# FFN weight scaling and casting moved to ScalarE, bursts of zero products on TensorE, and new orders on all engines

## The edit

Three things change. `clip_weight` made three passes over each weight on VectorE: multiply by the scale and take the minimum with 1, take the maximum with -1 into int16, cast to bf16. Now ScalarE multiplies by the scale in place (`scale_raw`), VectorE takes minimum and maximum in one pass into int16 (`clip_weight`), and ScalarE casts to bf16 (`cast_weight`). TensorE gets 20 calls of `keep_warm`, each four products of 512 columns of a tile of zeros, into a bank that nobody reads: four of them ahead of the first product, two between the products of slot 19, and fourteen in the last part of its list. And the lists of calls of all engines are in a new order (nearly all of the diff's 4,000 lines).

```diff
+            def keep_warm(i, b):
+
+                pe.wait_ge(S["still_set"], 1)
+                for _ in range(4):
+                    mm(bank[b][:, :], still[:, 0:1].to_broadcast([P, P]), still[:, 0:1].to_broadcast([P, 512]), start=True, stop=True)
 
             def embed_high(t, b):
 
@@ -825,7 +832,7 @@
...
-            embed_high(6, 7)
+            keep_warm(0, 0)
+            keep_warm(1, 1)
+            keep_warm(3, 2)
+            embed_direct(0, 3)
+            keep_warm(2, 4)
+            embed_direct(1, 5)
+            embed_direct(2, 6)
+            embed_high(3, 7)
+            embed_low(3, 7)
+            embed_high(4, 0)
+            embed_low(4, 0)
+            embed_high(5, 1)
+            embed_low(5, 1)
+            turn_ln1(0, 2)
+            turn_ln1(1, 4)
             pe.wait_ge(S["h_ready"], 1)
-            turn_ln1(1, 0)
...
             def up(t, half, b_gate, b_up):
...
-                    pe.wait_ge(S["clipped"], 4)
+                    pe.wait_ge(S["weight_cast"], 2)
...
+            def scale_raw(j):
+
+                act.wait_ge(S["scaled"], 3 * j + 3)
+                act.activation(w_raw[j], w_raw[j], ACT.Copy, scale=w_scale[:, j:j + 1]).then_inc(S["raw_scaled"], 1)
+
+            def cast_weight(j):
+
+                dst = (w_up[:, :, 0:INNER], w_up[:, :, INNER:], w_dn[:, :, :].rearrange("p c e -> p (c e)"))
+                act.wait_ge(S["raw_free"], j + 1)
+                cl = w_cl if j == 2 else w_cl.rearrange("p (k c) -> p k c", k=2)
+                act.copy(dst[j], cl).then_inc(S["weight_cast"], 1)
+
...
-                    act.wait_ge(S["clipped"], 6)
+                    act.wait_ge(S["weight_cast"], 3)
...
+            def fill_still():
+
+                dve.memset(still[:, :], 0.0).then_inc(S["still_set"], 1)
 
...
-            def clip_weight(j, step):
-
-                dst = (w_up[:, :, 0:INNER], w_up[:, :, INNER:], w_dn[:, :, :].rearrange("p c e -> p (c e)"))
-                if step == 0:
-                    dve.wait_ge(S["scaled"], 3 * j + 3)
-                    ts(w_raw[j], w_raw[j], w_scale[:, j:j + 1], 1.0, ALU.mult, ALU.min).then_inc(S["clipped"], 1)
-                elif step == 1:
-                    dve.wait_ge(S["clipped"], 2 * j + 1)
-                    free(dve, S["clipped"], 2 * j)
-                    ts(w_cl, w_raw[j], -1.0, None, ALU.max).then_inc(S["raw_free"], 1)
-                else:
-                    dve.wait_ge(S["raw_free"], j + 1)
-                    cl = w_cl if j == 2 else w_cl.rearrange("p (k c) -> p k c", k=2)
-                    dve.tensor_copy(dst[j], cl).then_inc(S["clipped"], 1)
+            def clip_weight(j):
+
+                dve.wait_ge(S["raw_scaled"], j + 1)
+                free(dve, S["weight_cast"], j)
+                ts(w_cl, w_raw[j], 1.0, -1.0, ALU.min, ALU.max).then_inc(S["raw_free"], 1)
 
```

The order of the loads on SyncE, at its beginning:

```diff
@@ -409,34 +410,33 @@
 
             load_tok(0)
             load_first(0)
+            load_first(1)
             load_tok(1)
-            load_first(1)
+            load_first(2)
             load_tok(2)
-            load_first(2)
             load_x(1)
+            load_x(2)
             load_bias_tok()
-            load_x(2)
             load_x(3)
             load_x(4)
+            load_qkv()
             load_x(5)
-            load_weight(0)
             load_x(6)
             load_x(7)
+            load_comp()
             load_x(8)
-            load_qkv()
             load_x(9)
-            load_weight(1)
+            load_proj()
+            load_weight(0)
             load_x(10)
             load_x(11)
-            load_comp()
-            load_proj()
             spread_part(1, True)
+            load_x(12)
+            load_weight(1)
             spread_part(0, False)
-            load_x(12)
+            load_x(13)
             spread_part(0, True)
-            load_x(13)
             spread_part(1, False)
-            load_weight(2)
```

The end of TensorE's list:

```diff
+            up(23, 0, 0, 2)
             pe.wait_ge(S["sg_ready"], 45)
+            keep_warm(4, 6)
+            pe.wait_ge(S["prod_ready"], 45)
+            up(23, 1, 3, 7)
+            down(19, 6)
             pe.wait_ge(S["sg_ready"], 46)
-            up(23, 1, 6, 5)
-            pe.wait_ge(S["prod_ready"], 45)
             turn_z(24, 4)
-            down(19, 7)
+            pe.wait_ge(S["sg_ready"], 47)
+            pe.wait_ge(S["prod_ready"], 46)
+            up(24, 0, 0, 5)
             pe.wait_ge(S["dn_read"], 19)
-            pe.wait_ge(S["sg_ready"], 47)
-            up(24, 0, 3, 2)
-            pe.wait_ge(S["prod_ready"], 46)
+            keep_warm(7, 1)
+            pe.wait_ge(S["prod_ready"], 47)
             pe.wait_ge(S["sg_ready"], 48)
-            up(24, 1, 1, 6)
+            up(24, 1, 2, 3)
+            down(20, 4)
             pe.wait_ge(S["dn_read"], 20)
-            down(20, 7)
-            down(21, 4)
-            pe.wait_ge(S["prod_ready"], 47)
-            down(22, 0)
+            keep_warm(6, 6)
             pe.wait_ge(S["prod_ready"], 48)
-            down(23, 5)
+            keep_warm(19, 7)
+            keep_warm(18, 1)
             pe.wait_ge(S["sg_ready"], 49)
-            down(24, 3)
+            down(21, 0)
+            pe.wait_ge(S["sg_ready"], 50)
+            keep_warm(14, 2)
+            pe.wait_ge(S["prod_ready"], 49)
+            down(22, 5)
+            keep_warm(5, 6)
+            pe.wait_ge(S["dn_read"], 21)
+            down(23, 4)
+            pe.wait_ge(S["prod_ready"], 50)
+            keep_warm(15, 3)
+            down(24, 7)
+            keep_warm(8, 1)
 
```

More of the change, by code:

```diff
@@ new lines, in _ @@
+            embed_high(9, 0)
+            pe.wait_ge(S["rest_ready"], 1)
+            compress(0, 1)
+            embed_low(8, 5)
+            pe.wait_ge(S["h_ready"], 8)
+            project_qk(2, 6)
+            embed_low(9, 0)
+            project_global(0, 4)
+            pe.wait_ge(S["rest_ready"], 2)
+            embed_high(10, 2)
+            embed_high(11, 7)
+            pe.wait_ge(S["v_ready"], 1)
+            setup(3)
+            turn_ln1(7, 1)
+            pe.wait_ge(S["h_ready"], 9)
@@ new lines, in _ @@
+            embed_high(13, 2)
+            pe.wait_ge(S["v_ready"], 2)
+            score(0, 0, 4)
+            pe.wait_ge(S["h_ready"], 12)
+            score(0, 1, 7)
+            pe.wait_ge(S["ln1t_ready"], 8)
+            score(0, 2, 1)
+            pe.wait_ge(S["ln1t_ready"], 9)
+            score(0, 3, 5)
+            pe.wait_ge(S["rest_ready"], 4)
+            turn_ln1(9, 3)
+            pe.wait_ge(S["gv_ready"], 1)
+            score(0, 4, 6)
+            pe.wait_ge(S["s_read"], 1)
+            weight_total(1, 4)
@@ new lines, in _ @@
+            embed_low(12, 0)
+            pe.wait_ge(S["s_read"], 2)
+            score(0, 5, 7)
+            project_qk(4, 3)
+            pe.wait_ge(S["s_read"], 3)
+            score(1, 0, 1)
+            pe.wait_ge(S["s_read"], 4)
+            score(1, 1, 5)
+            pe.wait_ge(S["s_read"], 5)
+            turn_shifts(0, 6)
+            pe.wait_ge(S["s_read"], 6)
+            score(2, 0, 7)
+            pe.wait_ge(S["s_read"], 7)
+            score(2, 1, 1)
+            pe.wait_ge(S["h_ready"], 13)
@@ new lines, in _ @@
+            score(2, 2, 0)
+            pe.wait_ge(S["s_read"], 8)
+            score(2, 3, 5)
+            pe.wait_ge(S["sh_read"], 1)
+            score(2, 4, 6)
+            pe.wait_ge(S["s_read"], 9)
+            turn_shifts(1, 7)
+            embed_low(13, 2)
+            pe.wait_ge(S["s_read"], 10)
+            score(2, 5, 1)
+            pe.wait_ge(S["sh_read"], 2)
+            embed_high(14, 7)
+            pe.wait_ge(S["s_read"], 11)
+            scores_t(0, 0, 0)
+            pe.wait_ge(S["s_read"], 12)
@@ new lines, in _ @@
+            weigh(0, 3)
+            pe.wait_ge(S["ln1t_ready"], 11)
+            weigh(1, 1)
+            pe.wait_ge(S["sh_read"], 3)
+            project_v(2, 2)
+            weight_total(2, 0)
+            pe.wait_ge(S["ln1t_ready"], 12)
+            turn_out(0, 4)
+            score(3, 0, 5)
+            scores_t(2, 0, 3)
+            pe.wait_ge(S["rest_ready"], 6)
+            score(3, 1, 6)
+            pe.wait_ge(S["scaled"], 7)
+            scores_t(2, 1, 0)
+            pe.wait_ge(S["ot_ready"], 2)
@@ new lines, in _ @@
+            scores_t(2, 2, 1)
+            pe.wait_ge(S["ao_ready"], 1)
+            score(3, 2, 4)
+            pe.wait_ge(S["exp_ready"], 11)
+            scores_t(2, 3, 3)
+            pe.wait_ge(S["s_read"], 15)
+            score(3, 3, 5)
+            pe.wait_ge(S["exp_ready"], 12)
+            scores_t(2, 4, 0)
+            pe.wait_ge(S["s_read"], 16)
+            turn_out(1, 6)
+            pe.wait_ge(S["exp_ready"], 13)
+            score(3, 4, 1)
+            pe.wait_ge(S["s_read"], 17)
@@ new lines, in _ @@
+            pe.wait_ge(S["aot_ready"], 2)
+            turn_heads(2, 5)
+            pe.wait_ge(S["s_read"], 25)
+            project_out(0, 6)
+            pe.wait_ge(S["sh_read"], 4)
+            scores_t(3, 0, 2)
```

(267 more changed lines are left out.)

2777 lines of the change are left out of this document (1220 added, 1557 removed).

## What the kernel has to compute

```python
def _weight_quant(w):
    scale = 1.0 / jnp.clip(jnp.mean(jnp.abs(w)), 1e-05)
    wq = jnp.clip(jnp.round(w * scale), -1.0, 1.0) / scale
    return w + jax.lax.stop_gradient(wq - w)
def _act_quant(x):
    scale = 127.0 / jnp.clip(jnp.max(jnp.abs(x), axis=-1, keepdims=True), 1e-05)
    xq = jnp.clip(jnp.round(x * scale), -128.0, 127.0) / scale
    return x + jax.lax.stop_gradient(xq - x)
def _bitlinear(x, w):
    return jnp.einsum('bsi,oi->bso', _act_quant(x), _weight_quant(w))
def _L0_ffn_ref(x, w_gate, w_up, w_down):
    gate = jax.nn.silu(_bitlinear(x, w_gate))
    up = _bitlinear(x, w_up)
    return _bitlinear(gate * up, w_down)

# x: (128, 3, 224, 224), patches of 16x16 embedded to 256 features, 196 tokens an image
h = _L0_tok_ref(x, L0_tok_W, L0_tok_b)                       # patches @ W.T + b
h = h + _L0_attn_ref(_layernorm(h), ...)                     # causal attention: 8 local heads, 8 heads over
                                                             # tokens compressed 4 to 1, and a gate between them
h = h + _L0_ffn_ref(_layernorm(h), w_gate, w_up, w_down)     # 256 -> 1024 -> 256, ternary weights
return h
```

## Where the time went without the edit

| | before |
|---|---|
| median of 3 runs (range) | 344.48 us (342.14 to 362.57) |
| profiled execution | 342.75 us; slowest core's span 341.0 us |
| spans of the eight cores | 338.2 to 341.0 us |
| mean granted TensorE clock, by core | 0.966 to 0.976 |
| PE / PEld busy | 301.7 us (88%) / 231.0 us (68%) |
| DVE / ACT / POOL busy | 265.8 (78%) / 242.5 (71%) / 228.7 us (67%) |
| HBM | 15.02 MB read, 3.21 MB written |

### One profiled run, no edit

The page is one execution under the profiler, slowest core; times in us unless marked ns, Lnnn a source line. Parts: engine busy times, 40 slices in busy tenths (PEclk is TensorE's granted clock), DMA queues, the critical chain, the costliest instruction groups (busy, mean ns, idle before and its releaser), DMA issues. The chain is left out here.

```text
span 341.0 us, 9111 instructions; the slowest of 8 cores (338.2 to 341.0 us)
## 1 busy us (share of the span) xinstructions
PE 301.7 (88%) x3070; PEld 231.0 (68%) x3070; DVE 265.8 (78%) x706; ACT 242.5 (71%) x494; POOL 228.7 (67%) x459
## 2 busy tenths in 40 slices
PE   3999997799899999998999999999999998782954
PEld 1788886688688578686886777888666775440433
DVE  0456893696688999797789998766999998799790
ACT  2227752128376999999888879875779899896772
POOL 6036999588878485498878668687737718377223
PEclk9999999799999999999999999999999999797897
DMA  6589796833932452159553862263362232223252
GB/s 170 168 275 285 221 202 165 161 46 111 159 62 68 119 117 69 27 130 158 123 64 91 127 129 68 33 121 89 80 121 50 50 47 49 40 55 62 77 124 86
DMA packets 57744, 37.53 MB, mean 110 GB/s; under 512 B 37106, under 2 KB 53858, under 8 KB 57314
## 3 DMA queue, kind: packets, MB, share of 16 engines
q1 hardware_dynamic: 57698, 36.95, 49.8%
HBM read 15.02 MB, written 3.21 MB: 53 GB/s over the span
## 5 line engine op out<-in xcount | busy, mean ns | idle before, releaser
L2615 DVE TENSOR_REDUCE nmax<-bank 68x2 f32<-68x392 f32 (+2 forms) x104 | 59.0, 590 | 7.4 <-PE bank L708 4.4
L833 PE MATMUL bank<-w_up,zt 128*128 128x512 bf16 (+1 forms) x200 | 51.7, 396 | 4.3 <-ACT zt L2031 3.4
L1976 ACT ACTIVATE pt<-bank 128x392 f32<-128x392 f32 (+2 forms) x112 | 46.7, 472 | 8.3 <-PE bank L748 5.3
L2042 ACT ACTIVATE sg<-bank,au 128x512 f32<-128x512 f32 (+1 forms) x50 | 33.3, 688 | 8.8 <-PE bank L833 8.3
L2489 DVE TENSOR_TENSOR prod<-bank,sg 128x512 f32<-128x512 f32 (+1 forms) x50 | 33.5, 682 | 4.8 <-ACT sg L2042 4.6
L3331 POOL TENSOR_SCALAR_AFFINE_SELECT pt<-pt 128x1024 f32<-128x1024 f32 (+1 forms) x32 | 29.3, 930 | 9.8 <-ACT pt L1976 9.6
L833 PEld LDWEIGHTS bank<-w_up,zt 128*128 128x128 bf16 (+1 forms) x200 | 18.5, 101 | 24.9 <-issue 4.9
L3347 POOL TENSOR_TENSOR x_lo<-xt,x_hi 128x768 fp32r<-128x768 f32 (+1 forms) x18 | 33.0, 1833 | 3.2 <-ACT x_hi L1888 3.2
L610 PE MATMUL bank<-w_hi,x_hi 128*128 128x256 f32 (+1 forms) x132 | 34.8, 299 | 0.0
L3373 POOL TENSOR_TENSOR res<-res,h 128x256 f32<-128x256 f32 (+1 forms) x25 | 18.5, 745 | 22.9 <-ACT res L2061 22.9
L613 PE MATMUL bank<-w_lo,x_hi 128*128 128x256 f32 (+1 forms) x132 | 33.2, 287 | 0.0
(11 more groups left out here) (168 smaller groups left out, 865.0 us busy)
## 6 DMA issues: line engine op xcount, KB each, us to landing
xt<-in_x SPq DMA_DIRECT2D x23, 384.0 KB, 5.5
ks<-part SPq DMA_DIRECT2D x48, 98.0 KB, 3.7
qs<-part SPq DMA_DIRECT2D x48, 98.0 KB, 3.3
out<-res SPq DMA_DIRECT2D x24, 128.0 KB, 1.9
gqs<-gpart SPq DMA_DIRECT2D x24, 49.0 KB, 2.3
gks<-gpart SPq DMA_DIRECT2D x24, 49.0 KB, 2.6
prod<-in_ffn_gate SPq DMA_DIRECT2D x1, 1024.0 KB, 7.5
pr_room<-in_ffn_up SPq DMA_DIRECT2D x1, 1024.0 KB, 8.8
```

What stands on the lines that cost most here:

```text
L833: m = mm(bank[b][0:n, :], zt[:, t % 2, k, 0:n], w_up[:, k, c:c + HALF], start=(k == 0), stop=(k == 1))
L1976: act.activation(dst, src, ACT.Exp, scale=HD ** -0.5).then_inc(S["exp_ready"], 1)
L2042: act.activation(sg[0:n, half, :], bank[b][0:n, :], ACT.Silu, scale=au[0:n, s, 0, i:i + 1]).then_inc(S["sg_ready"], 1)
L2615: dve.tensor_reduce(o, i, AX_X, ALU.max, negate=True).then_inc(S["s_read"], 1)
```

## Measured

Run time went down by 1.5%.

The kernel after takes 338.64 us (median of 20 runs, 336.8 to 342.29), the kernel before 344.13 us (median of 20, most of them 342.1 to 345.8). The ratio is 0.9853, with a 95% interval of 0.9835 to 0.9871: 1.5% faster, about 5 us.

The account below looks back on a forecast made before the run. The prediction took TensorE to bound the middle of the kernel, with time to gain only from its gaps and slow clock. Terms of 1.5, 1, 1.5 and 1.5 us sum to 5.5 off 344.5: 339 us, range 332 to 345.

Parts of the forecast that it names:

- the loads' term: At the start: earlier x loads and later weight loads may give another 1 us, the first gap being mostly transfer waits.
- The weights' term: Mostly 40 to 130 us: 7 us off VectorE, 12 us onto ScalarE, worth about 1.5 us as TensorE has few gaps.
- The step on the first bursts: First 20 us: zero products cannot help there, since the clock is 1.00 already.
- The late bursts' term: Tail: zero products raise the 0.79 clock; nearly 4 us less busy time, about 1.5 us on the chain ending last.
- The tail order's term: Tail: the new order of the work there may give 1.5 us more.
- The strongest way to the other side: ScalarE's 12 us of new passes delay exponentials at 100 to 130 us, bursts block tail products: kernel ends at 347 us.

## Review

### Why the prediction came out at the right time, and which of its steps did not hold

The measured 338.64 us lies beside the forecast of 339 us, within its range of 332 to 345 us. But the forecast summed five terms: 1.5 us for the weight passes, 1 us for the loads, nothing for the zero products at the start, 1.5 us for those in the tail, and 1.5 us for the tail's new order. The first and the last were too small, the loads' term did not show, and the nothing for the start rested on a wrong reading. That their sum came out is partly luck.

**The main cause: the weight work that left VectorE.** Put into the orders of before by itself, it took the kernel from 343.69 to 340.66 us, a ratio of 0.9935 (0.9894 to 0.9975), where the whole change has 0.9853; it moved the last local attention product 3.5 us forward, and the mean span of the cores fell by 3.4 us of the whole change's 5.2. So it is about half of the gain or somewhat more. With the nine old passes put back into the new kernel, the three of a weight one behind the other, it took 350.6 us in place of 338.64 us, slower than before the change (ratio 1.0216): the new orders depend on the new weight work. The late bursts add about 0.5%. All orders and loads together add about 0.3% to the weight work (0.9902 without any burst, against 0.9935; these intervals overlap, so the size of that share is not settled), and no run has the orders without the weight work and without the bursts.

**Why a pass on VectorE costs so much: GpSimd is held up beside it.** Means of the eight cores: the nine passes take VectorE 12.1 us in the kernel before, and the operations of GpSimd that run beside them take 6.6 us longer in sum than the median of the same operations. With the three passes that are left (3.8 us) this excess is 3.1 us in the orders of before and 1.9 us in the kernel after; with the nine put back there it is 5.9 us. Beside VectorE's sums of the weights, 2.3 us each, it is nothing. TensorE waits for GpSimd's results: between 40 and 130 us for 4.2 us before, 2.5 us with the weight work alone changed, 1.4 us after, and 6.0 us with the old passes put back.

**The weights' term was too small, because it left out the clock.** The prediction took the shift between engines to be worth about 1.5 us, by TensorE's gaps between 60 and 130 us. Measured it is about 3 us by the medians, and 2.2 us by the ratio, with an interval from 0.9 to 3.6 us. With the weight work alone changed, TensorE's idle time between 40 and 100 us fell from 4.9 to 3.1 us, mean of the cores, which is about what the prediction had. But its granted clock rose as well, from 0.92 to 0.97 between 40 and 60 us and from 0.94 to 0.98 between 60 and 80 us, and that is an estimated 1.5 us more (stretch times the missing share). The prediction priced the slow clock of the tail and not this one. With the old passes put back the same two parts are the loss: 4.7 us of idle time and 5.2 us of clock between 40 and 130 us, of 10.1 us at the last attention product; the clock between 100 and 130 us was 0.89 on the slowest core, where it was 1.00. The sizes of the passes were about right: VectorE lost 8.3 us of them where the prediction had 7, and ScalarE took 11.8 us where it had 12.

**The loads' term did not show, and the runs point the other way.** The prediction gave 1 us to loading x earlier and the weights later. No run moved the loads alone. But the weights now arrive when the transfers of queries, keys and x are thick (the DMA share between 40 and 60 us was 0.71 to 1.04 by core). VectorE, which before never waited for the down weight, waited 0.5 to 3.1 us for it, TensorE had a gap of 0.9 to 3.6 us near 70 us, and its clock was below 1.00 between 60 and 80 us on six cores. With nearly all of that weight's transfer left out, both waits vanished on all cores and the mean span fell by another 3 us, from 334.1 to 331.0 us; that is a bound on what the transfer costs, not the price of its new place. Nor did the earlier x loads close the first gap: the first product with split inputs came 1 us earlier (15.9 against 17.0 us, mean of the cores), and without the four bursts at the start not at all (17.0 us).

**The step on the first bursts rested on a wrong reading, though its forecast of no gain held.** The prediction said that the clock is 1.00 already in the first 20 us, so that zero products cannot help there. The row does say 1.00, but the first four products of 128x256 took 2.07 us in the kernel before and 1.02 us behind the bursts:

```profile
4.72 2.07 PE L599 MATMUL bank<-pt,xt 128*128 128x256 f32 x4 [4.72 <-DMA xt<-in_x]
```

```profile
5.64 1.02 PE L600 MATMUL bank<-pt,xt 128*128 128x256 f32 x4
```

The 36 first products took 12.4 us before and 8.6 us after. At twice the time the array ran at the lower of its two levels, 1.2 GHz, and the record did not show it. The Trainium skill, "TensorE: Matmul & The Clock Gate", section "What's actually happening", states that the slow clock is the default and activity releases it; by that rule the durations in the trace agree, and the trace of the clock does not. The same page of the Trainium skill warns of that record in its "HAM trace caveats" under "Seeing it yourself". Still the kernel gained nothing from the bursts at the start: without them it had a ratio of 0.981 (0.9769 to 0.9851). Their lead was 1 us at the first product with split inputs and 0.4 us at the first local attention product. The stand near 70 us, which was longer with them in the profiled executions (2.3 us of idle time against 1.6 between 60 and 80 us, and a clock of 0.88 against 0.96), then took more than that. What they are worth without this stand is open.

**The late bursts' term was right in mechanism, and its size lies within what was measured.** The forecast was 1.5 us. (The 13.4 us of idle time that the prediction read in the last 32 us hold 1 us behind the core's end at 341.0 us; no term rests on it.) Without the sixteen late bursts the ratio is 0.9907 in place of 0.9853, which is 1.9 us (the intervals, 0.9876 to 0.9938 and 0.9835 to 0.9871, come close to each other); the medians differ by 1.1 us and the mean spans by 0.6 us. The clock from 310 us on is 0.80 without them (slowest core) in place of 0.99. That bursts would stand in front of real products was half right: 5.3 us of bursts (four pieces of 0.87 to 2.62 us) lie on the chain that ended last, but products at full speed repay it.

```profile
324.08 2.62 PE bank L607 x12
326.70 0.87 PE bank L848 x8
327.57 0.87 PE bank L607 x4
328.44 0.87 PE bank L848 x8
329.32 0.87 PE bank L607 x4
330.19 0.89 PE bank L848 x8
```

These pieces are of the chain that ended last in the kernel after: TensorE (L607 bursts, L848 `down`) goes from burst to `down` to burst without a gap. Without the late bursts it stood idle for 5.9 us ahead of `down` from 300 us on.

**The tail order's term was too small for the tail, and part of it was paid for elsewhere.** It was put at 1.5 us. From the last local attention product to the end, cores took 51.0 us before and 48.6 us after with the late bursts left out, 2.4 us less by order alone (47.9 us with the bursts). But the new orders also have TensorE idle for 3.3 us between 100 and 130 us, where it was 0.9 us before (means of the cores), and all orders and loads together brought only some 0.3% of the kernel's time, about 1 us.

**The strongest way to the other side did not come.** ScalarE's new passes were to delay the exponentials until 347 us. In the orders of before, placed where ScalarE was idle, they cost nothing that can be seen. In the new kernel TensorE does wait for ScalarE between 100 and 135 us, for 2.1 us, but with ScalarE's new passes taken away it waits 2.6 us there, so they are not the reason.

### What to carry to other kernels

Price a long VectorE pass by what GpSimd does beside it as well as by what stands behind it in VectorE's own queue, and count what the clock of TensorE loses after the stand: 5.9 us of passes put back cost 12 us here. When orders and loads are moved together, look for new waits on transfers and at the spread of the cores, since the metric is the slowest one. And try zero products at each place by itself: here they paid at the end, and at the start they sped up the first products but not the kernel.

### What the runs showed of the hardware that was not expected

**Small GpSimd operations take as long as the VectorE pass beside them.** With the old weight passes put back, GpSimd's operations on 128x16 elements, 0.22 us each elsewhere, took 1.73, 1.18 and 0.65 us beside VectorE's three passes over 128x2048 elements (111.56 to 114.81 us), each ending within 0.1 us of the end of a pass; on the same core one took 2.26 us and ended with the first of the up weight's passes. Beside VectorE's sums over 128x2048 elements (2.3 us) no GpSimd operation took over 0.04 us more than its median elsewhere.

**A stand of TensorE whose place depends on the number of instructions ahead of it.** L776 multiplies compressed attention weights and values, L799 transposes, L589 sums a weight over partitions. Core 5, TensorE's timeline (start, us; idle before). After:

```profile
67.89 1.04 PE L776 MATMUL bank<-pt,vg 49*32 49x49 f32 x62
72.55 0.32 PE L776 MATMUL bank<-pt,vg 49*32 49x49 f32 x2 [3.62 <-issue]
```

Without any bursts:

```profile
72.74 0.38 PE L589 MATMUL bank<-w_sum,ones 128*128 128x1 f32 x2 [0.89 <-DVE w_sum L2563]
72.98 0.53 PE L799 MATMUL bank<-id_f,ots 128*128 128x128 f32 x3
75.25 0.27 PE L799 MATMUL bank<-id_f,ots 128*128 128x128 f32 x1 [1.75 <-issue]
```

The gap stands in the middle of a group, where no semaphore is waited for: ahead of the last 2 of 64 products, and, with the four bursts at the start (16 products) left out, 15 products later (2 of that group, 8, 2 and 3 more), within one of the 16: it comes behind 584 products in the one kernel and 583 in the other. It stays at the first place when only the late bursts are left out (1.4 to 2.9 us on the eight cores), and vanishes when nearly all of the down weight's transfer is left out. This is what waiting for instructions would look like, fetched through the same busy DMA engines, but no run looked at the fetch itself. The Trainium skill, "Runtime: NRT & Kernel Launch", section "Instruction fetch mechanics", states that the sequencer fetches its instructions in blocks by its own DMA queue and that crossing a block is mostly hidden. A place fixed by the count of instructions agrees with blocks; if the gap is such a crossing, it was not hidden here, with 0.9 to 3.6 us.

**The clock record is 1.00 from the first microsecond**, while products take twice their time (2.07 us for the first four of the kernel before, against 1.02 us for the same four behind zero products). In the first stretch of a kernel the durations are to be read, and not the record.
